# Turning weighted adjacency blocks by DMA transposes instead of on TensorE, in a GNN kernel

## The chip, the cores and the metric

The kernel runs on one core of a Trainium2 chip. The metric is the device time in microseconds (us). A core has five engines that run their own instruction streams and wait for one another on semaphores: PE (TensorE, matrix products), DVE (VectorE), ACT (ScalarE), POOL (GpSimd) and SP (SyncE, which here only issues DMAs).

## The reference

There are 3125 nodes with 256 features and 50000 edges, sorted by destination. `src` is uniform, `dst` is skewed to low numbers.

```
edge_index = stack([src, dst])
h  = segment_sum(edge_weight[:, None] * x[dst], src)     # first layer, weighted
x  = layernorm(x + h @ W0.T + b0)
for 5 layers:                                            # unweighted, mean over neighbours
    agg = segment_sum(out[src], dst) / max(deg, 1)
    out = relu((0.1 * x0 + 0.9 * agg) @ W1)
x  = layernorm(x + out)
```

## The kernel before, in words

Nodes stand in NB = 25 blocks of 128. The kernel turns the edge list into dense adjacency matrices, once with weights (for the first layer) and once with counts (for the five others), and then does everything with matmuls in f16, with high and low parts where more accuracy is wanted.

*Head.* SP loads the edge arrays as 98 rows of 512: 97 full rows in one DMA (line 306) and the rest of 336 in another (line 307). DVE waits for all of them (line 616), splits the indices and finds for each window of 16 destinations the chunks of 128 edges that it takes. PE then makes y = x W0^T block by block (lines 426 and 437).

*Windows.* A destination block d has WPB = 8 windows of 16 nodes, 200 in all. A window needs one step of Q = 2 chunks and, where the edges are dense, further steps. For a step POOL makes scalars (407), DVE makes one-hot rows (710, 712, 716), ACT scales them by the weights (491, 494), and PE multiplies them (915 for counts, 918 and 921 for weights, six matmuls to a step) into banks of PSUM. At the window's end ACT copies the weights' high part to `wadj` and the counts to `adj` (503, 506), and DVE writes the low part of the weights (698). Two sides of PSUM alternate from window to window.

*Pairs.* When a block's `wadj` is whole it has to be turned, since the first layer sums over the other index. The 25 source blocks go in 13 pairs. For a pair PE transposes four 128x128 tiles into PSUM (931), ACT copies them to `wadjT` (515), PE multiplies them with y, three matmuls to a block (941), and DVE adds the result to `h` (724). Up to LAG = 22, block d-1's pairs are spread between block d's windows by the list PAIRS. The loop over these takes two blocks at a time. For want of space in SBUF, where y is laid over the still unused part of `adj`, blocks 23 and 24 do their windows first and all their pairs after, and so do the pairs of block 22.

*After.* DVE and ACT do the layernorm of h, SP has loaded W1 when the windows no longer need the table (semaphore tab_used), and stores h. ACT's first operation there is a copy of W1. PE then runs the five layers, mostly adjacency products (1026).

The order on each engine is written out by hand; nothing is planned by a program.

Of the kernel before, what the change touches and what calls it, by code (L numbers as in the profile page):

```python
# [4 lines left out]
def gnn_resnorm_kernel(  # L5
# [25 lines left out]
    P = 128  # L31
# [22 lines left out]
    G = 5  # L54
    assert NB % G == 0 and NB <= KM and KC == 2 and NW * WIN <= FAR and NCH - 1 + Q <= NCHP and LAYERS % 2 == 1

# [19 lines left out]
    BLOCK, WBLOCK, YBLOCK = NB * P * 2, 2 * NB * P * 2, 2 * D * 2  # L76
    LAG = (adj_end - adj_start - WBLOCK) // BLOCK - 1
    wadj1_start = adj_end - WBLOCK
    Y_IN = (wadj1_start - YBLOCK - adj_start) // BLOCK - 1
    y_start = wadj1_start - Y_IN * YBLOCK  # L80

    Y_GAP = WBLOCK // (YBLOCK // 2)
    y, y_end = place("y", (P, 2 * NB + Y_GAP, D), F16, y_start)

    def y_at(d):

        at_d = d * 2 + ((d + (32 - Y_IN)) >> 5) * Y_GAP
        return at_d if isinstance(at_d, int) else at_d.with_bounds(min_val=0, max_val=2 * NB + Y_GAP - 2)

    assert NB <= 32 and WBLOCK % (YBLOCK // 2) == 0 and LAG % 2 == 0 and WPB == 8  # L90
    for d in range(1, Y_IN + 1):
        assert y_start + (d - 1) * YBLOCK >= adj_start + (d + 1) * BLOCK
# [8 lines left out]
    wadj0, o = place("wadj0", (P, 2, NB, P), F16, y_end)  # L101
    wadj1, _ = place("wadj1", (P, 2, NB, P), F16, wadj1_start)
# [5 lines left out]
    wadjT, o = place("wadjT", (P, 2, 2, 2, P), F16, o)  # L108

# [4 lines left out]
    scal, o = place("scal", (P, 3, Q, 4), F32, o)  # L114
    assert o <= h_start
# [27 lines left out]
    identh, _ = place("identh", (P, P), F16)  # L143
# [13 lines left out]
    lo_rows, key_rows = [t for t, _ in lo_rows], [t for t, _ in key_rows]  # L157
    tab, o = place("tab", (P, NCHP, 4), F32, o)
    iota_key, o = place("iota_key", (P, NB, WIN), F16, o)
    assert o <= nc.sbuf_usable_end  # L160
# [22 lines left out]

    x1_dram = nc.dram_tensor("x1_scratch", [P, NB, D], F32).ap()
# [6 lines left out]
    CNT, WGT, TRB, L0B = 0, 2, (4, 7), 5  # L191
# [5 lines left out]
    PAIRS = [range(0,1),range(1,3),range(3,5),range(5,7),range(7,9),range(9,11),range(11,13),range(0)]  # L197
    trh = [ps[:, bank, :].bitcast(F16).rearrange("p (s h c) -> p s h c", s=4, h=2)[:, 0:2] for bank in TRB]

    def sem(name):  # L200
# [26 lines left out]
    wadj_turned, wadjT_copied, l0_done, l0_added = (  # L227
        sem(n) for n in ("wadj_turned", "wadjT_copied", "l0_done", "l0_added"))
# [5 lines left out]
            cnt_copied: 2, wgt_copied: 2, wgt_hi: 1, wadj_turned: 1, wadjT_copied: 1, l0_done: 1, l0_added: 1}  # L234
# [63 lines left out]
    with nc.Block() as block:  # L298

        @block.sync  # L300
        def _(sp):

            sp.wait_ge(raw_cleared, 3)
            for raw, given in ((dst_raw, dst), (src_raw, src), (wgt_raw, edge_weight)):
                full = (NR - 1) * ROW
                sp.dma_start(raw[0:NR - 1, :], given[0:full].rearrange("(r e) -> r e", e=ROW)).then_inc(edges_in, 16)
                sp.dma_start(raw[NR - 1:NR, 0:REST], given[full:E].rearrange("(r e) -> r e", r=1)).then_inc(edges_in, 16)
# [4 lines left out]
            sp.dma_start(bias[:], b0.rearrange("(o d) -> o d", o=1).broadcast_to([P, D])).then_inc(bias_in, 16)  # L312

# [42 lines left out]
        def _(pool):  # L356
# [56 lines left out]
            with pool.Fori(0, NB) as d:  # L413
                windows = load_block(pool, regs, d, True)
                for k in range(WPB):
                    window_scalars(d * WPB + k + 1, d * (WPB // 2) + (k + 1) // 2, 1 - k % 2, windows[k])
            for q in range(Q):
                pool.wait_ge(scal_ready[0][q], NWP // 2 + 1)
# [49 lines left out]
        def _(act):  # L468
            start(act, hi_split, z_hi, cnt_copied, wgt_hi, wadjT_copied)
# [7 lines left out]
            for i in range(NB + 1):  # L477
                if i < NB:
                    split_item_hi(i, i % G)
                if i > 0:  # L480
                    keep_item_hi(i - 1, (i - 1) % G, y[:, y_at(i - 1):y_at(i - 1) + 2].rearrange("p c f -> p (c f)"))
# [17 lines left out]
            def copy_window(d, slot, column, pair, side, end):  # L499
# [3 lines left out]
                nc.scalar.activation(wadj[slot][:, 0, :, bass.ds(column, WIN)],  # L503
                                     ps[:, WGT + side, 0:NB * WIN].rearrange("p (b j) -> p b j", j=WIN),
                                     ACT.Copy).then_inc(wgt_hi, 1)
                nc.scalar.activation(adj[:, d * 2 + column // HALF, :, bass.ds(column % HALF, WIN)],
# [3 lines left out]
            def copy_pair(d, q):  # L510
                n = min(2, NB - 2 * q)
                act.wait_ge(wadj_turned, count(wadj_turned, d * NPAIR + q + 1))

                act.wait_ge(l0_done, count(l0_done, d * NPAIR + max(q - 1, 0)))
                nc.scalar.activation(wadjT[:, q % 2, 0:n], trh[q % 2][:, 0:n], ACT.Copy).then_inc(wadjT_copied, 1)  # L515

            def block_windows(d, slot, lagging):
                if lagging:

                    act.wait_ge(l0_done, count(l0_done, (d - 1) * NPAIR))  # L520
                windows = load_block(act, regs, d)
                for k in range(0, WPB, 2):
                    for side, window in ((0, windows[k]), (1, windows[k + 1])):
                        pair = d * (WPB // 2) + k // 2
                        if lagging:

                            copy_window(d, slot, (k + side) * WIN, pair, side, window[0])
                            weight_rows(pair + side, 1 - side, window)
                        else:
                            weight_rows(pair + side, 1 - side, window)  # L530

                            copy_window(d, slot, (k + side) * WIN, pair, side, window[0])
                        if lagging:
                            for q in PAIRS[k + side]:
                                copy_pair(d - 1, q)


            weight_rows(0, 0, load_first(act, regs))
            block_windows(0, 0, False)
            with act.Fori(0, LAG // 2) as two:  # L540
                for s in (1, 2):
                    block_windows(two * 2 + s, s % 2, True)
            for q in range(NPAIR):
                copy_pair(LAG, q)
            with act.Fori(LAG + 1, NB) as d:
                block_windows(d, 0, False)
                for q in range(NPAIR):
                    copy_pair(d, q)

            act.wait_ge(w1_in, 16)  # L550
            act.wait_ge(wgt_copied, count(wgt_copied, NW))
            act.wait_ge(rows_used[0][Q - 1], NWP // 2 + 1)
# [42 lines left out]
        def _(dve):  # L595
# [19 lines left out]
            dve.wait_ge(edges_in, 6 * 16)  # L615
# [71 lines left out]
            for i in range(NB + 1):  # L687
                if i < NB:
                    split_item_lo(i, i % G)
                if i > 0:  # L690
                    keep_item_lo(i - 1, (i - 1) % G, y[:, y_at(i - 1):y_at(i - 1) + 2].rearrange("p c f -> p (c f)"))
# [4 lines left out]
            def weights_lo(w, slot, column, side):  # L696
                dve.wait_ge(wgt_hi, count(wgt_hi, w + 1))
                nc.vector.tensor_tensor(out=wadj[slot][:, 1, :, bass.ds(column, WIN)],  # L698
                                        in0=ps[:, WGT + side, 0:NB * WIN].rearrange("p (b j) -> p b j", j=WIN),
                                        in1=wadj[slot][:, 0, :, bass.ds(column, WIN)],  # L700
                                        op=ALU.subtract).then_inc(wgt_copied, 1)
# [19 lines left out]
            def add_pair(d, q):  # L721
                n = min(2, NB - 2 * q)
                dve.wait_ge(l0_done, count(l0_done, d * NPAIR + q + 1))
                nc.vector.tensor_tensor(out=h[:, 2 * q:2 * q + n, :],  # L724
                                        in0=ps[:, L0B + q % 2, 0:n * D].rearrange("p (b c) -> p b c", c=D),
                                        in1=h[:, 2 * q:2 * q + n, :], op=ALU.add).then_inc(l0_added, 1)

            def block_windows(d, slot, lagging):
                windows = load_block(dve, regs, d)
                for k in range(0, WPB, 2):  # L730
                    w = d * WPB + k
                    for side, window in ((0, windows[k]), (1, windows[k + 1])):

                        onehot_steps(d * (WPB // 2) + k // 2 + side, 1 - side, window)
                        weights_lo(w + side, slot, (k + side) * WIN, side)
                        if lagging and k + side > 0:
                            for q in PAIRS[k + side - 1]:
                                add_pair(d - 1, q)
                if lagging:
                    for q in PAIRS[WPB - 1]:  # L740
                        add_pair(d - 1, q)


            onehot_steps(0, 0, load_first(dve, regs))
# [318 lines left out]
```

## Time and profile before

| | us |
|---|---|
| median of 3 runs | 1660.83 (1660.13 to 1665.27) |
| the profiled execution's own time | 1663.19 |
| its span | 1661.4 |

| engine | busy us | share |
|---|---|---|
| PE | 1473.8 | 89% |
| DVE | 979.3 | 59% |
| ACT | 757.3 | 46% |
| POOL | 169.9 | 10% |

The DMA queues moved 28768 packets, 41.74 MB, a mean of 25 GB/s. The mean granted clock of PE was 0.971 of its full speed. The share of an engine is a mean over the head, the windows and the layers, which have different limits; the rows below are therefore by stretch. A line such as L724 is a line of the kernel. "Idle before" is the time in which the engine stood before the instructions of a group, with what ended most of it.

### The profile page before, as it was taken

What the parts mean: (1) busy time and instruction counts of PE and PEld (TensorE: products, weight loads), DVE (VectorE), ACT (ScalarE), POOL (GpSimd) and SP (SyncE); (2) the same over time, 40 slices, a digit from 0 to 9 for tenths busy, and PEclk for the clock granted to TensorE, in tenths of its full rate; (3) what the DMA queues carried; (4) which work ended last, traced back from release to release, by engine and by line L of the source; (5) the groups of instructions that cost most, each with busy time, mean ns of one, the idle gap of its engine ahead of it and who ended that gap; (6) DMA issues with size and microseconds to landing.
All of it is one profiled execution on the core that took longest, in us unless ns stands there. A gap on an engine that the chain in (4) does not pass through costs nothing.

```text
span 1661.4 us, 35863 instructions
## 1 busy us (share of the span) xinstructions
PE 1473.8 (89%) x9672; PEld 890.4 (54%) x9673; DVE 979.3 (59%) x2971; ACT 757.3 (46%) x2012; POOL 169.9 (10%) x711
## 2 busy tenths in 40 slices
PE   0677899999998998898746999999999999999996
PEld 0432556656566666666434455555555555555553
DVE  2666789889888988888675777322222222223444
ACT  0367889889888988887743111111111111110000
POOL 1322222222211111111100000000000000000000
PEclk9999999999999999999877999999999999999998
DMA  3000000000000000000013100111111101112112
GB/s 101 1 1 1 1 2 1 2 2 1 2 2 2 2 1 2 2 2 1 1 54 113 32 23 23 34 34 34 34 34 34 30 22 33 34 51 96 34 34 94
DMA packets 28768, 41.74 MB, mean 25 GB/s; under 512 B 1695, under 2 KB 27539, under 8 KB 28470
## 3 DMA queue, kind: packets, MB, share of 16 engines
q1 hardware_dynamic: 28598, 39.98, 7.5%
q14 instruction: 126, 1.03, 0.2%
q8 instruction: 44, 0.72, 0.2%
HBM read 30.21 MB, written 9.77 MB: 24 GB/s over the span
## 4 chain that ended last, share of the span: by engine, by line
PE 74%; DVE 11%; issue 7%; ACT 3%; DVEq 1%; DMA 1%; POOLq 1%; SPq 1%; ACTq 0%; POOL 0%
PE ps L1026 39%; PE ps L941 10%; PE ps L1000 5%; PE ps L918 5%; PE ps L915 5%; PE ps L921 5%; PE ps L931 4%; DVE h L724 2%; DVE lo_rows L710 2%; DVE key_rows L712 1%; DMA wgt_raw<-in_edge_weight 1%; ACT lo_rows L491 1%; ACT wadj L503 1%; DVE lo_rows L716 1%; PE ps L437 1%
## 5 line engine op out<-in xcount | busy, mean ns | idle before, releaser
L1026 PE MATMUL ps<-adj,xs 128*128 128x448 f16 x3500 | 677.5, 354 | 12.4 <-DVE xs L783 12.4
L1026 PEld LDWEIGHTS ps<-adj,xs 128*128 128x128 f16 x3500 | 343.7, 98 | 324.9 <-issue 16.5
L915 PE MATMUL ps<-key_rows,lo_rows 128*128 128x400 f16 x666 | 228.3, 343 | 47.6 <-DVE key_rows L712 44.9
L585 ACT ACTIVATE hT<-x0T 128x448 f16<-128x448 f32 x70 | 40.4, 577 | 488.6 <-DVE x0T L834 488.6
L491 ACT ACTIVATE lo_rows<-lo_rows,scal 128x128 f16<-128x128 f16 x666 | 239.0, 400 | 43.8 <-DVE lo_rows L710 43.2
L941 PE MATMUL ps<-y,wadjT 128*128 (+1 forms) x1875 | 241.9, 276 | 8.5 <-ACT wadjT L515 6.9
L918 PE MATMUL ps<-key_rows,lo_rows 128*128 128x400 f16 x666 | 228.6, 343 | 5.3 <-ACT lo_rows L491 4.3
L921 PE MATMUL ps<-key_rows,lo_rows 128*128 128x400 f16 x666 | 228.4, 343 | 1.0
L832 DVE TENSOR_TENSOR mean<-ps,inv 128x448 f32<-128x448 f32 x70 | 43.7, 625 | 310.4 <-PE ps L1026 306.2
L724 DVE TENSOR_TENSOR h<-ps,h 128x512 f32<-128x512 f32 (+1 forms) x325 | 203.5, 660 | 16.3 <-PE ps L941 15.7
L941 PEld LDWEIGHTS ps<-y,wadjT 128*128 128x128 f16 x1875 | 178.9, 99 | 60.3 <-ACT wadjT L515 14.7
L712 DVE TENSOR_SCALAR key_rows<-iota_key,scal 128x400 f16<-128x400 f16 x666 | 210.4, 316 | 0.0
L407 POOL TENSOR_TENSOR scal<-tab,win_key 128x4 f32 (+1 forms) x666 | 146.1, 221 | 600.7 <-ACT lo_rows L491 341.8
L710 DVE TENSOR_SCALAR lo_rows<-iota_lo,scal 128x128 f16<-128x128 f16 x666 | 165.1, 248 | 68.9 <-issue 29.8
L515 ACT ACTIVATE wadjT<-ps 128x512 f16<-128x512 f16 (+1 forms) x325 | 172.1, 575 | 14.4 <-PE ps L931 14.4
L698 DVE TENSOR_TENSOR wadj<-ps,wadj 128x400 f16<-128x400 f32 x200 | 114.0, 570 | 52.2 <-ACT wadj L503 49.5
L494 ACT ACTIVATE lo_rows<-lo_rows,scal 128x128 f16<-128x128 f16 x333 | 130.9, 393 | 0.0
L503 ACT ACTIVATE wadj<-ps 128x400 f16<-128x400 f32 x200 | 100.2, 501 | 65.8 <-PE ps L921 41.6
L915 PEld LDWEIGHTS ps<-key_rows,lo_rows 128*128 128x128 f16 x666 | 66.0, 99 | 111.4 <-DVE key_rows L712 53.8
L931 PE MATMUL ps<-identh,wadj 128*128 128x128 f16 x1250 | 102.3, 221 | 20.7 <-issue 18.8
L846 DVE SCALAR_TENSOR_TENSOR xs<-ps,xs 128x256 f16<-128x256 f32 x100 | 42.4, 424 | 110.8 <-ACT xs L589 110.8
L931 PEld LDWEIGHTS ps<-identh,wadj 128*128 128x128 f16 x1250 | 85.2, 99 | 34.4 <-issue 29.9
(122 smaller groups left out, 948.7 us busy)
## 6 DMA issues: line engine op xcount, KB each, us to landing
x0T<-x0T_scratch SPq DMA_DIRECT2D x35, 448.0 KB, 3.8
inv<-inv_scratch SPq DMA_DIRECT2D x28, 224.0 KB, 3.8
x_scratch<-h SPq DMA_DIRECT2D x5, 640.0 KB, 2.9
x0T_scratch<-x0T_ring SPq DMA_DIRECT2D x25, 128.0 KB, 2.1
h<-x_scratch SPq DMA_DIRECT2D x1, 3200.0 KB, 10.1
h<-in_x SPq DMA_DIRECT2D x1, 3072.0 KB
result<-h SPq DMA_DIRECT2D x4, 384.0 KB
result<-h SPq DMA_DIRECT2D x3, 512.0 KB
```

The source lines that it names most:

```text
L407: nc.gpsimd.tensor_tensor(out=scal[:, s, q, :], in0=tab[:, chunk + q, :], in1=win_key[:, w, :], op=ALU.subtract).then_inc(scal_ready[s][q], 1)
L491: nc.scalar.activation(rows[:, q, 1, :], rows[:, q, 0, :], ACT.Copy, scale=scal[:, s, q, 2:3]).then_inc(wh_made[s][q], 1)
L515: nc.scalar.activation(wadjT[:, q % 2, 0:n], trh[q % 2][:, 0:n], ACT.Copy).then_inc(wadjT_copied, 1)
L710: nc.vector.tensor_scalar(rows[:, q, 0, :], iota_lo[:], scal[:, s, q, 1:2], None, ALU.is_equal).then_inc(lo_made[s][q], 1)
L712: nc.vector.tensor_scalar(key_rows[s][:, q], iota_key[:], scal[:, s, q, 0:1], None, ALU.is_equal).then_inc(key_made[s][q], 1)
L724: nc.vector.tensor_tensor(out=h[:, 2 * q:2 * q + n, :], in0=ps[:, L0B + q % 2, 0:n * D].rearrange("p (b c) -> p b c", c=D), in1=h[:, 2 * q ...
L915: nc.tensor.matmul(ps[:, CNT + side, 0:NB * WIN], lo_rows[s][:, q, 0, :], keys, start=first, stop=True, skip_group_check=True)
L918: nc.tensor.matmul(ps[:, WGT + side, 0:NB * WIN], lo_rows[s][:, q, 1, :], keys, start=first, stop=True, skip_group_check=True)
L921: nc.tensor.matmul(ps[:, WGT + side, 0:NB * WIN], lo_rows[s][:, q, 2, :], keys, start=False, stop=True, skip_group_check=True).then_inc(ro ...
L931: last = nc.tensor.transpose(trh[q % 2][:, b % 2, half, :], wadj[slot][:, half, b, :], identh[:])
L941: last = nc.tensor.matmul(to, wadjT[:, q % 2, b % 2, a, :], y[:, y_at(d) + c, :], start=(n == 0), stop=(n == 2))
L1026: last = nc.tensor.matmul(ps[:, AGG + n % 2 * 2 + k, 0:GW], xs[:, layer % 2, b, c, k * P:(k + 1) * P], adj[:, g * GH:(g + 1) * GH, b, :], ...
```

## The change

- `wadjT` is filled by DMA transposes from SP in place of PE transposes and ACT copies. A block is turned in eight pieces (PIECES: source blocks 0 to 3, then threes) into four slots.
- PE multiplies one piece of block d-1 at the head of each window of block d from window 2 on, ahead of its one-hot matmuls; the pieces 6 and 7 follow at windows 0 and 1 of block d+1. DVE adds one step later. Four banks of PSUM take the products in place of two.
- ACT always copies a window before it makes the next window's weighted rows. It waits at a block's start until the `wadj` of two blocks earlier has been turned.
- The lag now covers all blocks but the last. To make room, `wadj` is laid out (block, high/low, column), its second buffer lies at the start of `adj`, and the counts of blocks 0 and 1 are first kept further on in `adj`, stored to DRAM during block 1 and brought back after the last block.
- Windows 196 to 199, which hold no node, are left out.
- The edge arrays' 97 full rows are loaded as 96 and 1.

```diff
             for raw, given in ((dst_raw, dst), (src_raw, src), (wgt_raw, edge_weight)):
-                full = (NR - 1) * ROW
-                sp.dma_start(raw[0:NR - 1, :], given[0:full].rearrange("(r e) -> r e", e=ROW)).then_inc(edges_in, 16)
-                sp.dma_start(raw[NR - 1:NR, 0:REST], given[full:E].rearrange("(r e) -> r e", r=1)).then_inc(edges_in, 16)
+                even, full = (NR - 1) // 16 * 16, NR - 1
+                for r0, r1 in ((0, even), (even, full)):
+                    sp.dma_start(raw[r0:r1, :], given[r0 * ROW:r1 * ROW].rearrange("(r e) -> r e", e=ROW)).then_inc(edges_in, 16)
+                sp.dma_start(raw[full:NR, 0:REST], given[full * ROW:E].rearrange("(r e) -> r e", r=1)).then_inc(edges_in, 16)
...
+            sp.sem_inc(wadj_free, BIAS[wadj_free])
+            for d in range(NB):
+                sp.wait_ge(wgt_copied, count(wgt_copied, min((d + 1) * WPB, NWU)))
+                if d == 1:
+                    sp.wait_ge(cnt_copied, count(cnt_copied, 2 * WPB))
+                    sp.dma_start(adj_dram, adj[:, 2 * AWAY:2 * AWAY + 4].rearrange("p h b c -> p (h b c)")).then_inc(adj_spilled, 16)
+                for p, blocks in enumerate(PIECES):
+
+                    used = d * NB + PIECES[p - SLOTS][-1] + 1 - (0 if p >= SLOTS else NB)
+                    if used > 0:
+                        sp.wait_ge(l0_done, count(l0_done, used))
+                    sp.dma_start_transpose(
+                        wadjT[p % SLOTS][:, 0:len(blocks)].rearrange("p b h c -> p (b h) c"),
+                        wadj[d % 2][:, blocks[0]:blocks[-1] + 1].rearrange("p b h c -> p (b h c)"),
+                    ).then_inc(wadjT_ready[p % SLOTS], 16)
+                if d < NB - 1:
+                    for i in range(SLOTS):
+                        sp.wait_ge(wadjT_ready[i], 32 * (d + 1))
+                    sp.sem_inc(wadj_free, 1)
+            sp.wait_ge(adj_spilled, 16)
+            sp.dma_start(adj[:, 0:4].rearrange("p h b c -> p (h b c)"), adj_dram).then_inc(adj_back, 16)
...
-            def copy_pair(d, q):
-                n = min(2, NB - 2 * q)
-                act.wait_ge(wadj_turned, count(wadj_turned, d * NPAIR + q + 1))
-
-                act.wait_ge(l0_done, count(l0_done, d * NPAIR + max(q - 1, 0)))
-                nc.scalar.activation(wadjT[:, q % 2, 0:n], trh[q % 2][:, 0:n], ACT.Copy).then_inc(wadjT_copied, 1)
...
+            def block_windows(d, place_, slot, n):
                 windows = load_block(act, regs, d)
...
+                for k in range(n):
+                    pair, side = d * (WPB // 2) + k // 2, k % 2
+                    copy_window(place_, slot, k, pair, side, windows[k][0])
+                    weight_rows(pair + side, 1 - side, windows[k])
...
-            def block_windows(d, slot, lagging):
+            def block_windows(d, slot, n, before):
                 windows = load_block(dve, regs, d)
...
+                for k in range(n):
+                    pair, side = d * (WPB // 2) + k // 2, k % 2
+                    onehot_steps(pair + side, 1 - side, windows[k])
+                    weights_lo(d * WPB + k, slot, k * WIN, side)
+
+
+                    if k >= 3 and before >= 1:
+                        add_piece(d - 1, k - 3)
+                    elif k < 3 and before >= 2:
+                        add_piece(d - 2, k + 5)
...
-            def turn_weights(d, slot, q):
-
-                pe.wait_ge(wadjT_copied, count(wadjT_copied, d * NPAIR + max(q - 1, 0)))
-                for b in range(2 * q, min(2 * q + 2, NB)):
-                    for half in range(2):
-                        last = nc.tensor.transpose(trh[q % 2][:, b % 2, half, :], wadj[slot][:, half, b, :], identh[:])
-                last.then_inc(wadj_turned, 1)
...
+            def multiply_piece(d, p, rows=P):
+                pe.wait_ge(wadjT_ready[p % SLOTS], d * 32 + 16 * (p // SLOTS + 1))
+                for b in PIECES[p]:
+                    q = b // 2
+                    if b % 2 == 0:
+
+                        added = q - 3 if q >= 4 else (NPAIR - 1 - q) // 4 * 4 + q + 1 - NPAIR
+                        added = d * NPAIR + added
+                        if not isinstance(added, int) or added > 0:
+                            pe.wait_ge(l0_added, count(l0_added, added))
+                    to = ps[:, L0B + q % 4, (b % 2) * D:(b % 2 + 1) * D]
                     for n, (a, c) in enumerate(((0, 0), (0, 1), (1, 0))):
...
+                        last = nc.tensor.matmul(to, wadjT[p % SLOTS][0:rows, b - PIECES[p][0], a, :], y[0:rows, d * 2 + c, :],
                                                 start=(n == 0), stop=(n == 2))
...
+                for k in range(n):
                     w = d * WPB + k
...
+                    if k >= 2 and before >= 1:
+                        multiply_piece(d - 1, k - 2)
+                    elif k < 2 and before >= 2:
+                        multiply_piece(d - 2, k + 6)
+                    window_products(w + 1, d * (WPB // 2) + k // 2 + k % 2, 1 - k % 2, windows[k])
...
+            for p in range(n - 2, WPB):
+                multiply_piece(NB - 2, p)
+            for p in range(WPB):
+                multiply_piece(NB - 1, p, HALF)
```

## Rows read from the trace of the kernel before

**Rows 1.** Stretches: start:end, length, busy PE, PEld, DVE, ACT, POOL; clock, DMA, GB/s.

```profile
0.00:29.89 29.89, 0.00 (x0) 0.01 (x1) 1.21 (x7) 1.30 (x2) 5.74 (x20) 1.00 0.33 105
29.89:125.45 95.56, 61.07 (x360) 34.98 (x360) 61.53 (x210) 41.60 (x120) 27.48 (x72) 1.00 0.04 12
125.45:176.50 51.05, 38.89 (x181) 14.81 (x180) 34.80 (x159) 38.11 (x106) 12.19 (x60) 1.00 0.00 1
176.50:217.50 41.00, 37.38 (x258) 21.67 (x257) 32.99 (x132) 33.71 (x96) 9.63 (x44) 1.00 0.00 1
217.50:729.80 512.30, 472.28 (x3738) 323.37 (x3737) 445.04 (x1535) 449.94 (x1233) 102.09 (x454) 0.97 0.01 2
729.80:752.10 22.30, 21.14 (x175) 14.92 (x174) 20.69 (x67) 20.24 (x54) 3.94 (x18) 0.93 0.00 1
...
773.50:786.70 13.20, 11.57 (x125) 9.99 (x125) 8.64 (x14) 7.44 (x13) 0.00 (x0) 1.00 0.01 1
...
850.60:1661.40 810.80, 762.47 (x4321) 427.12 (x4321) 313.82 (x675) 99.11 (x233) 0.00 (x0) 0.97 0.14 45
```

**Rows 2.** Timeline of one-step windows in block 21: start us, us, engine, line, operation.

```profile
734.17 1.47 PE L941 MATMUL ps<-y,wadjT 128*128 x12
...
735.48 0.61 PE L931 MATMUL ps<-identh,wadj 128*128 128x128 f16 x8
...
735.92 0.33 PE L915 MATMUL ps<-key_rows,lo_rows 128*128 128x400 f16 x1
...
736.94 1.47 PE L941 MATMUL ps<-y,wadjT 128*128 x12
...
737.22 0.50 ACT L503 ACTIVATE wadj<-ps 128x400 f16<-128x400 f32 x1
...
738.24 1.28 DVE L724 TENSOR_TENSOR h<-ps,h 128x512 f32<-128x512 f32 x2
...
738.58 0.40 ACT L494 ACTIVATE lo_rows<-lo_rows,scal 128x128 f16<-128x128 f16 x1
```

**Rows 3.** Timeline of the start: SP's DMA issues and who comes after them.

```profile
4.22 7.58 SPq L307 DMA_DIRECT2D src_raw<-in_src  x1
...
12.33 7.62 SPq L307 DMA_DIRECT2D wgt_raw<-in_edge_weight  x1
...
21.26 11.88 SPq L311 DMA_DIRECT2D h<-in_x  x1
29.89 0.43 DVE L617 TENSOR_SCALAR src_lo<-src_raw 98x512 int32<-98x512 int32 x1 [25.97 <-DMA wgt_raw<-in_edge_weight]
...
52.17 1.09 PE L426 MATMUL ps<-identf,h 128*128 128x128 f32 x4 [3.45 <-DVEq L680]
```

**Rows 4.** DMA issues: count, KB each, median us from issue to landing.

```profile
x0T_scratch<-x0T_ring SPq DMA_DIRECT2D x25, 128.0 KB, 2.1
h<-x_scratch SPq DMA_DIRECT2D x1, 3200.0 KB, 10.1
```

**Rows 5.** Groups of instructions in blocks 2 to 20: busy us, mean ns | idle before.

```profile
L724 DVE TENSOR_TENSOR h<-ps,h 128x512 f32<-128x512 f32 x228 | 147.2, 679 | 2.5 <-PE ps L941 2.0
...
L515 ACT ACTIVATE wadjT<-ps 128x512 f16<-128x512 f16 x228 | 124.2, 591 | 0.6 <-PE ps L931 0.6
L710 DVE TENSOR_SCALAR lo_rows<-iota_lo,scal 128x128 f16<-128x128 f16 x454 | 112.4, 248 | 34.3 <-issue 27.5 <-PE ps L921 4.8
...
L698 DVE TENSOR_TENSOR wadj<-ps,wadj 128x400 f16<-128x400 f32 x153 | 87.0, 569 | 30.5 <-ACT wadj L503 28.1
...
L931 PE MATMUL ps<-identh,wadj 128*128 128x128 f16 x950 | 76.1, 221 | 17.0 <-issue 17.0
```

**Rows 6.** Timeline of bare windows in block 23.

```profile
787.96 0.48 ACT L503 ACTIVATE wadj<-ps 128x400 f16<-128x400 f32 x1
...
790.24 0.48 ACT L503 ACTIVATE wadj<-ps 128x400 f16<-128x400 f32 x1
```

**Rows 7.** The page's costliest group.

```profile
L1026 PE MATMUL ps<-adj,xs 128*128 128x448 f16 x3500 | 677.5, 354 | 12.4 <-DVE xs L783 12.4
```

More of the change, by code:

```diff
@@ L114, in gnn_resnorm_kernel @@
     scal, o = place("scal", (P, 3, Q, 4), F32, o)
+    wadjT = []
+    for i in range(2):
+        t, o = place(f"wadjT{i}", (P, len(PIECES[i]), 2, P), F16, o)
+        wadjT.append(t)
     assert o <= h_start
@@ L157, in gnn_resnorm_kernel @@
     lo_rows, key_rows = [t for t, _ in lo_rows], [t for t, _ in key_rows]
+    identh, _ = place("identh", (P, P), F16, outT_end)
     tab, o = place("tab", (P, NCHP, 4), F32, o)
     iota_key, o = place("iota_key", (P, NB, WIN), F16, o)
+    for i in range(2, SLOTS):
+        t, o = place(f"wadjT{i}", (P, len(PIECES[i]), 2, P), F16, o)
+        wadjT.append(t)
     assert o <= nc.sbuf_usable_end
@@ new lines, in wadj_place_free @@
+            def wadj_place_free(d):
+                act.wait_ge(wadj_free, count(wadj_free, d - 1))
+            weight_rows(0, 0, load_first(act, regs))
+            for d in range(2):
+                block_windows(d, AWAY + d, d, WPB)
+            with act.Fori(1, NB // 2) as two:
+                for s in range(2):
+                    d = two * 2 + s
+                    wadj_place_free(d)
+                    if s == 1:
+                        act.wait_ge(adj_spilled, 16)
+                    block_windows(d, d, s, WPB)
@@ new lines, in _ @@
+            onehot_steps(0, 0, load_first(dve, regs))
+            for d in range(2):
+                block_windows(d, d, WPB, d)
+            with dve.Fori(1, NB // 2) as two:
+                for s in range(2):
+                    block_windows(two * 2 + s, s, WPB, 2)
+            n = NWU - (NB - 1) * WPB
+            block_windows(NB - 1, 0, n, 2)
+            for p in range(n - 3, WPB):
+                add_piece(NB - 2, p)
+            for p in range(WPB):
+                add_piece(NB - 1, p)
@@ L980, in _ @@
+            for d in range(2):
+                block_windows(d, WPB, d)
+            with pe.Fori(1, NB // 2) as two:
+                for s in range(2):
+                    block_windows(two * 2 + s, WPB, 2)
+            n = NWU - (NB - 1) * WPB
+            block_windows(NB - 1, n, 2)
+            for p in range(n - 2, WPB):
+                multiply_piece(NB - 2, p)
+            for p in range(WPB):
+                multiply_piece(NB - 1, p, HALF)
             pe.wait_ge(ones_made, 1)
-            pe.wait_ge(wadjT_copied, count(wadjT_copied, NB * NPAIR))
+            pe.wait_ge(adj_back, 16)
```

184 lines of the change are left out of this document (58 added, 126 removed).

## The prediction

> **What bounds the kernel now.** I read the stretches first, then the costs of single lines, then the order in time of one window, and the start and the DMA issues last.
>
> The stretches show the stages [rows 1]. The head ends at 29.89 us with PE and DVE idle. Tables and y = x W0^T take until 125.45. Windows run from there to 850.60, and the layers take 810.80 us more. The profiled execution took 1663.19 us: 1661.4 of span and 1.8 around it, 2.4 above the median 1660.83.
>
> The window stage, 725 us, is where the change works. In its long middle (blocks 2 to 20, 512.30 us) PE is busy 472.28, ACT 449.94 and DVE 445.04 [rows 1]: three engines are nearly full, so taking work from two leaves the third. The timeline says which one sets the pace [rows 2]. PE has no gap: twelve multiplications start at 734.17, eight transposes at 735.48, six one-hot matmuls at 735.92, and the next twelve at 736.94. A window with two pairs is therefore 1.31 + 0.44 + 1.02 = 2.77 us, all PE. That is the bound to be lifted.
>
> Behind it, blocks 22 to 24 are worse. At 773.50 the lag ends and pairs run alone for 13.20 us [rows 1], then windows run alone, and so on twice more.
>
> **The change part by part.**
>
> *Edges.* Three DMAs of 97 rows become DMAs of 96 and 1. SP stands 7.58 and 7.62 us in the two issues of REST behind a 97-row copy, and DVE starts only at 29.89, released by the last of these loads [rows 3]. Nine issues in place of six at about 0.45 us (SP gets from the end of the stall at 11.80 to its next long issue at 12.33 in one such) end near 7 us; landing adds 2.1, that of a 128 KB DMA [rows 4]. DVE starts near 9.5: -20 us. Bounds: nothing, if 96 rows are no faster, and -21. I take -20. Next late would be x, behind the same queue: its tail's issue ends at 33.14, but PE wants x at 52.17 [rows 3]; both move up about as far, so x stays covered.
>
> The Trainium skill (DMA: Bandwidth & Descriptors, "Why a DMA increments its semaphore by 16 and not by 1") says that a copy uses the largest count of engines up to 16 that divides the slowest dimension, hence one engine for 97 rows and sixteen for 96. The 7.6 us stalls agree; by the rule the 20 us stands, without it the term could be nothing.
>
> *Middle, blocks 2 to 21.* 950 transposes and 228 two-block copies with their tails leave PE and ACT in the middle alone [rows 5]. PE keeps 1.02 for a one-step window plus nine matmuls at 0.11, about 2.0 us. ACT's loop is then the copy of a window after PE's last matmul, the rows of the next, and that matmul again: L503 at 737.22, L494 at 738.58 ending 738.98, a last matmul of 0.34 and some 0.1 to each release, about 2.2 to 2.3 us [rows 2]; the bare windows show 2.28 between copies (787.96, 790.24) [rows 6]. DVE loses nothing: two adds stay 1.28 us [rows 2]. Its 445.04 us over 152 windows are the new floor. On top stay the waits at the loop's turn, "issue" before L710, 27.5 us over the nine or ten turns of the middle, 2.9 each [rows 5]: the new loop also turns eleven times in all. Floor: 445 + 28 = 473, a gain of 39. The other bound is no gain, if adds (now one or two to a window, unevenly) and the wait for L503 (28.1 us before L698 [rows 5]) keep DVE idle as now. Of the 40 us of such idle time I keep a little over half: 19 blocks save 17, block 21 saves 1. Together -18 us.
>
> *Blocks 0 and 1.* No piece comes before block 1. The ACT order changes in block 0: the copy is put ahead of the next window's weights, where it can delay them by its length. 51.05 us [rows 1] holds more idle DVE than the middle. I take 0, bounds -2 and +8.
>
> *Blocks 22 to 24.* Now 98.5 us from 752.10 to 850.60 [rows 1]. After: block 22 and 23 lag at 20.8 each (DVE's 20.69 busy of block 21's 22.30 [rows 1] and hardly any idle), one loop turn of 2.9, four windows of block 24 at 2.6 (the last four windows hold no node): 10.4. Then 14 pieces. Each costs DVE 1.6 adds of 0.64, about 1.04, and PE 0.99: 14.6, plus about 3 for the first DMA of the last block. Sum 72.5: -26 us. Bounds: -32 (no DMA wait), and -10 if four slots must each wait out a round of DMA latency.
>
> *The transposes, the unknown.* A piece is three or four blocks, hi and lo, 128x768 or 128x1024 f16, 192 or 256 KB; 200 of them. Nothing in the trace transposes by DMA. From below: 128 KB SBUF to HBM lands in 2.1 us, and 3200 KB in 10.1, 0.3 us per 100 KB [rows 4], so some 3 us to landing and under 1 us of pace. From above: one engine's copy of 194 KB, 7.6 us [rows 3]. The code gives a piece four windows (slots), 10 us, between two uses, and the first piece of a block two to three windows, about 7 us, after its last weights. A latency of 3 to 6 us is hidden; what counts is the pace, which must stay under 2.6 us. Of the two ends I take the near one, for sixteen engines, because a piece has 128 partitions as the 2.1 us copy has: cost 0 while DVE hides it. Without that cover every 0.1 us of pace costs 20 us.
>
> The skill disagrees with itself here. VectorE: DVE Perf Modes ("The three transpose paths") gives 1309 ns for one 128x128 by DMA, which one after another would be 7.9 us for a piece of six; Advanced Engine Details and Errata ("X-Bar Transpose (TRN2)") says that transposes go as fast as ordinary DMAs. The first gives rival 2 below, the second my forecast; no row here decides.
>
> *What is added around.* Spill of 1.6 MB at block 1 (about 5 us by the 3200 KB row) ahead of that block's transposes: +1, bounds 0 and +4. Its way back and then w1 stand on SP behind the last transposes; ACT wants w1 before its first deviation. PE pauses 12.4 us there for the layernorm [rows 7], which hides the way back of 1.6 MB; ACT's deviation is part of that pause and may come late: +2, bounds 0 and +6. Transposes share the DMA engines with instruction loading at the loop's turns: +3, bounds 0 and +24 (2 us at each of 12 turns). Together +6.
>
> **Sum.** -20 - 18 + 0 - 26 + 6 = -58 from 1661.4, so a span of 1603, and against the median 1660.8 also 1603 us. I forecast 1603, own range 1580 to 1622.
>
> **The rivals.**
>
> 1. *Only head and tail gain.* The middle keeps its 2.77 per window because ACT's loop, uneven adds, or longer stalls at loop turns replace PE's load. For it: the 28.1 us before L698 are ACT's doing, and a further step costs DVE nearly what it costs PE (445 against 472). Against: the bare windows' 2.28. 1603 + 18 + 10 of instruction stalls = about 1631. Chance 0.20.
>
> 2. *The transposes bound the stage* (slower). Place: wait of PE for wadjT_ready at the head of a step. After block 0 (ends 156 with the head's gain) 200 pieces run at the DMA's pace S: the stage ends at 156 + 200 S + 8. It meets the old 850.6 at S = 3.43 us, the deciding point. At S = 4, 964: 1663 + 113 = about 1776 us. At the one-engine 7.6 us: 1684, so about 2496 us. For it: a transposed copy moves in short rows, and 200 x 192 KB = 39 MB is nearly the whole present DMA traffic (41.74 MB, in the table of the profile), in half the time; 7.6 exists in this trace. Against: DMA engines are idle in the middle (share 0.01 [rows 1]). Chance 0.13 for about 1776 and the neighbourhood, 0.05 for 2496.
>
> 3. *DVE quite full.* Middle -39, tail -32, head -21, around 0: -92, so 1569 us. For it: DVE may run one window ahead. Against: it never reached that in the middle now, 445 in 512. Chance 0.12.
>
> 4. *The DMA's pace is between 2.6 and 3.4*, or latencies show in part: 1630 to 1665. Chance 0.07.
>
> **How the numbers follow.** Forecast 0.43, rivals 0.20, 0.18, 0.12, 0.07. Something under 0.3% (5 us, about what a measurement of this kernel can tell from no change) is possible only in rival 4 and the edge of rival 2: 0.04. Slower by over 0.3%: 0.18. Faster: 0.78. The range 1568 to 1710 leaves out some 0.05 below and 0.14 above.
>
> **What would show it.** Right: DVE's L617 starts near 9.5 us; SP issues no copy of over 1 us in the head; in the middle PE busy about 80%, DVE above 90%, one-step windows 2.5 to 2.6 us apart at L698; PE's idle time before the multiplications under 20 us in all; the last add about 22 us after the last one-hot matmul. Wrong: PE's idle time before the multiplications released by DMA wadjT, with windows spaced at 3 us or more (rival 2); windows still 2.77 apart with ACT as releaser (rival 1); longer "issue" gaps at loop turns.

## The result, and the profile after

The changed kernel is slower: 1672.13 us (median of 15 runs) against 1662.56 for the kernel before (15 runs). The ratio is 1.0056, 95% interval 1.0044 to 1.0068. I had forecast 1603. The profiled execution has a span of 1667.6 us, 6.2 more than before.

Here are the stretches of the changed kernel, cut where its stages end (start:end, length, busy PE, PEld, DVE, ACT, POOL; granted clock, DMA share, GB/s).

```profile
0.00:7.51 7.51, 0.00 (x0) 0.01 (x1) 1.21 (x6) 1.30 (x2) 5.74 (x20) 1.00 0.35 93
7.51:102.59 95.08, 60.27 (x356) 34.71 (x356) 61.45 (x210) 41.34 (x119) 27.16 (x71) 1.00 0.12 37
102.59:154.24 51.65, 39.72 (x181) 15.05 (x180) 34.22 (x160) 36.38 (x107) 13.20 (x61) 1.00 0.06 12
154.24:192.58 38.34, 34.44 (x199) 17.39 (x198) 30.30 (x127) 27.96 (x83) 9.49 (x44) 1.00 0.26 72
192.58:771.38 578.80, 474.89 (x2915) 272.66 (x2914) 459.96 (x1602) 351.19 (x1029) 106.73 (x474) 0.95 0.31 58
771.38:831.10 59.72, 48.09 (x294) 28.51 (x294) 45.90 (x146) 32.64 (x94) 7.64 (x36) 0.91 0.35 64
831.10:856.72 25.62, 22.36 (x139) 15.70 (x136) 17.33 (x27) 1.26 (x5) 0.00 (x0) 0.74 0.66 162
856.72:1667.60 810.88, 762.95 (x4321) 427.02 (x4321) 313.77 (x676) 100.61 (x234) 0.00 (x0) 0.97 0.14 45
```

Read beside [rows 1], stage by stage:

| stage | before | after | difference | forecast |
|---|---|---|---|---|
| head, to the first window | 125.45 | 102.59 | -22.9 | -20 |
| blocks 0 and 1 | 92.05 | 89.99 | -2.1 | 0 |
| blocks 2 to 21 | 534.6 | 578.80 | +44.2 | -18 |
| block 22 to the last add | 98.5 | 85.34 | -13.2 | -26 |
| layers | 810.80 | 810.88 | +0.1 | +2 |

The forecast's other +4 us (spill, loop turns) lie in the blocks' stretches and are left out of the column. Blocks 2 to 21 lose 44.2 us, more than the 38.2 that head, first blocks and tail win together. Yet no engine is full there: PE is busy 474.89 of 578.80 us, DVE 459.96, ACT 351.19. ACT has indeed lost its copies, and the stage is bound by a wait. The groups of that stretch name it (busy us, mean ns | idle before, releasers):

```profile
L961 PE MATMUL ps<-y,wadjT 128*128 x1500 | 206.3, 287 | 88.7 <-DVE h L747 62.3 <-issue 24.0
...
L732 DVE TENSOR_SCALAR lo_rows<-iota_lo,scal 128x128 f16<-128x128 f16 x472 | 116.0, 246 | 56.6 <-PE ps L944 30.4 <-issue 26.1
```

The same group before, in the same blocks:

```profile
L941 PE MATMUL ps<-y,wadjT 128*128 x1500 | 192.1, 277 | 4.5 <-ACT wadjT L515 4.2 <-issue 0.3
```

Before, PE stood 4.5 us in all ahead of its multiplications. Now it stands 88.7 us there. Of these 24.0 are "issue", of which before 17.0 stood ahead of the transposes in blocks 2 to 20 [rows 5]. The new ones are the 62.3 released by L747, DVE's add. Over the whole run the list of PE's waits puts one to every block from 2 on:

```profile
PE ps L961 <- DVE h L747: 70.1, 23, 3.9
```

One of them in the timeline (start us, us, engine, line, operation), with block 16's windows 1 to 3 (blocks and windows are counted from 0):

```profile
619.96 1.15 PE L961 MATMUL ps<-y,wadjT 128*128 x9
620.16 0.50 ACT L541 ACTIVATE wadj<-ps 128x400 f16<-128x400 f32 x1 [0.96 <-PE ps L944]
...
620.82 0.56 DVE L720 TENSOR_TENSOR wadj<-ps,wadj 128x400 f16<-128x400 f32 x1
621.30 1.28 DVE L747 TENSOR_TENSOR h<-ps,h 128x512 f32<-128x512 f32 x2
...
622.09 0.33 PE L944 MATMUL ps<-key_rows,lo_rows 128*128 128x400 f16 x1
...
622.54 0.50 ACT L541 ACTIVATE wadj<-ps 128x400 f16<-128x400 f32 x1 [0.61 <-PE ps L944]
...
623.45 0.56 DVE L720 TENSOR_TENSOR wadj<-ps,wadj 128x400 f16<-128x400 f32 x1
623.93 1.01 DVE L747 TENSOR_TENSOR h<-ps,h 128x512 f32<-128x512 f32 x2
625.10 2.74 PE L961 MATMUL ps<-y,wadjT 128*128 x12 [2.68 <-DVE h L747]
627.63 0.54 PE L938 MATMUL ps<-key_rows,lo_rows 128*128 128x400 f16 x1
...
629.87 0.57 DVE L720 TENSOR_TENSOR wadj<-ps,wadj 128x400 f16<-128x400 f32 x1 [3.98 <-ACT wadj L541]
```

The reader is to follow four steps. PE multiplies piece 7 of block 14 at 619.96 and ends window 2 at 622.42. ACT copies that window at 622.54. DVE writes its low part at 623.45, and only then, by the order written for it, adds piece 7 (623.93 to 624.94). PE wants piece 0 of block 15 from 622.42 on, but starts at 625.10. Piece 7 ends with pair 12, which goes to bank 12 % 4 = 0, and piece 0 begins with pair 0, also bank 0. With 13 pairs on four banks these two stand next to each other. Everywhere else a bank comes round after four or five pairs, and its last add then lies at least two pieces back.

The wait costs twice. Behind the wait, the twelve multiplications take 2.74 us where such a group took 1.47 before [rows 2]: the granted clock has gone from 2.4 to 1.2 GHz. Such a stretch at 1.2 GHz begins at 18 of the 23 waits. In the stage the mean clock is 0.95 of full speed against 0.97 before. The low-part writes (L720) of these windows start 2.04, 2.63 and 6.42 us apart (618.78, 620.82, 623.45, 629.87), where one-step windows without the wait keep to 2.1 or 2.6.

The transposes are not what PE waits for. Only behind the last window does it wait for them, 2.5 us in all. They are short and well covered (count, median us from issue to landing):

```profile
wadjT<-wadj SPq DMA_TRANSPOSE x200, 2.7
```

### The profile page after: what moved, and what is told of

Same layout as the page of the kernel before. It is cut to its first block, busy times and chain, and to the rows that moved or that the text cites. A ratio compares the mean times of both kernels' runs of the same rounds, so it can differ in the third digit from the quotient of the medians.

```text
span 1667.6 us, 32047 instructions
## 1 busy us (share of the span) xinstructions
PE 1442.7 (87%) x8398; PEld 811.1 (49%) x8399; DVE 964.1 (58%) x2947; ACT 592.7 (36%) x1667; POOL 170.0 (10%) x703
## 4 chain that ended last, share of the span: by engine, by line
PE 69%; DVE 15%; issue 8%; ACT 4%; DVEq 2%; DMA 1%; ACTq 1%; POOLq 0%; POOL 0%; SPq 0%
PE ps L1034 39%; PE ps L961 7%; PE ps L941 6%; DVE h L747 5%; PE ps L1008 5%; PE ps L944 5%; PE ps L938 5%; DVE lo_rows L732 2%; DVE key_rows L734 2%; ACT lo_rows L528 1%; DVE lo_rows L738 1%; DVE wadj L720 1%; ACT wadj L541 1%; PE ps L474 1%; ACT adj L544 1%
## 5 line engine op out<-in xcount | busy, mean ns | idle before, releaser
L961 PE MATMUL ps<-y,wadjT 128*128 (+2 forms) x1875 | 261.1, 291 | 102.5 <-DVE h L747 70.1
L961 PEld LDWEIGHTS ps<-y,wadjT 128*128 128x128 f16 (+1 forms) x1875 | 184.8, 103 | 180.5 <-issue 130.7
L528 ACT ACTIVATE lo_rows<-lo_rows,scal 128x128 f16<-128x128 f16 x658 | 232.7, 398 | 44.0 <-DVE lo_rows L732 43.8
L938 PE MATMUL ps<-key_rows,lo_rows 128*128 128x400 f16 x658 | 226.1, 344 | 20.7 <-DVE key_rows L734 16.3
L941 PE MATMUL ps<-key_rows,lo_rows 128*128 128x400 f16 x658 | 225.9, 343 | 19.0 <-ACT lo_rows L528 10.1
L944 PE MATMUL ps<-key_rows,lo_rows 128*128 128x400 f16 x658 | 223.3, 339 | 1.0
L747 DVE TENSOR_TENSOR h<-ps,h 128x512 f32<-128x512 f32 (+1 forms) x325 | 204.3, 659 | 8.3 <-PE ps L961 8.2
L720 DVE TENSOR_TENSOR wadj<-ps,wadj 128x400 f16<-128x400 f32 x196 | 111.2, 567 | 76.1 <-ACT wadj L541 75.5
L531 ACT ACTIVATE lo_rows<-lo_rows,scal 128x128 f16<-128x128 f16 x329 | 129.3, 393 | 0.0
L941 PEld LDWEIGHTS ps<-key_rows,lo_rows 128*128 128x128 f16 x658 | 65.7, 100 | 98.9 <-ACT lo_rows L528 65.7
L938 PEld LDWEIGHTS ps<-key_rows,lo_rows 128*128 128x128 f16 x658 | 66.1, 100 | 94.9 <-issue 41.6
L544 ACT ACTIVATE adj<-ps 128x400 f32 (+1 forms) x196 | 97.7, 498 | 0.0
L944 PEld LDWEIGHTS ps<-key_rows,lo_rows 128*128 128x128 f16 x658 | 65.4, 99 | 57.4 <-DVE lo_rows L738 13.5
```

The source lines that it names most:

```text
L528: nc.scalar.activation(rows[:, q, 1, :], rows[:, q, 0, :], ACT.Copy, scale=scal[:, s, q, 2:3]).then_inc(wh_made[s][q], 1)
L531: nc.scalar.activation(rows[:, q, 2, :], rows[:, q, 0, :], ACT.Copy, scale=scal[:, s, q, 3:4]).then_inc(wl_made[s][q], 1)
L720: nc.vector.tensor_tensor(out=wadj[slot][:, :, 1, bass.ds(column, WIN)], in0=ps[:, WGT + side, 0:NB * WIN].rearrange("p (b j) -> p b j", j ...
L747: nc.vector.tensor_tensor(out=h[:, 2 * q:2 * q + n, :], in0=ps[:, L0B + q % 4, 0:n * D].rearrange("p (b c) -> p b c", c=D), in1=h[:, 2 * q ...
L938: nc.tensor.matmul(ps[:, CNT + side, 0:NB * WIN], lo_rows[s][:, q, 0, :], keys, start=first, stop=True, skip_group_check=True)
L941: nc.tensor.matmul(ps[:, WGT + side, 0:NB * WIN], lo_rows[s][:, q, 1, :], keys, start=first, stop=True, skip_group_check=True)
```

## The experiments

Each is timed against the kernel before, on one chip with the others of its group; the medians of the kernel before lay between 1662.05 and 1664.09 us.

**Other banks.** The pairs keep four banks, but so assigned that the add of a bank's last pair is at least two pieces back, at the block's turn too.

```diff
+    BANK = (0, 1, 2, 3, 0, 2, 1, 3, 2, 0, 1, 2, 3)
...
-                                            in0=ps[:, L0B + q % 4, 0:n * D]...
+                                            in0=ps[:, L0B + BANK[q], 0:n * D]...
...
-                        added = q - 3 if q >= 4 else (NPAIR - 1 - q) // 4 * 4 + q + 1 - NPAIR
+                        added = max(r for r in range(-NPAIR, q) if BANK[r % NPAIR] == BANK[q]) + 1
...
-                    to = ps[:, L0B + q % 4, (b % 2) * D:(b % 2 + 1) * D]
+                    to = ps[:, L0B + BANK[q], (b % 2) * D:(b % 2 + 1) * D]
```

> The changed kernel with another assignment of the 13 pairs to the four PSUM banks (0 1 2 3 0 2 1 3 2 0 1 2 3, the same for every block), and the waits on the adds to match; nothing else. Theory A (bank cycle): at window 2 of each block PE waits for the add of pair 12, which shared bank 0 with the next block's pair 0, and DVE makes that add only behind the copy of PE's previous window. PE's idle time before the multiplications released by DVE's add falls from 70.1 us (23 times) to under 10, the third window of a block from 4.8 to 8.4 us to about 3, and blocks 2 to 21 from 578.8 us to about 510: about 1598 us. Rival B (the transposes are late and hide behind it): the same idle time comes back released by the DMA, over 40 us of it, and the time stays above 1640. Rival C (clock): the half-clock stretches after each block's start come from elsewhere and stay, some 1625 us.

Measured: 1580.35 us, ratio 0.9499 (0.9481 to 0.9517). Blocks 2 to 21, then block 22 to the last window:

```profile
192.48:691.96 499.48, 454.38 (x2915) 262.38 (x2914) 458.74 (x1602) 351.49 (x1029) 106.57 (x474) 0.99 0.35 68
691.96:740.05 48.09, 43.35 (x294) 26.39 (x294) 45.85 (x146) 32.73 (x94) 7.71 (x36) 1.00 0.40 77
```

The same instructions in 499.48 us in place of 578.80, with DVE busy 458.74 as in the changed kernel and the clock at 0.99. PE is busy 454.38 us in place of 474.89 for the same matmuls: these 20.5 us I put down to the lower clock. Window 2 of a block (here 18) now reads:

```profile
606.83 0.51 ACT L542 ACTIVATE wadj<-ps 128x400 f16<-128x400 f32 x1 [0.61 <-PE ps L945]
607.06 1.55 PE L962 MATMUL ps<-y,wadjT 128*128 x12 [0.35 <-DVE h L748]
607.77 0.57 DVE L721 TENSOR_TENSOR wadj<-ps,wadj 128x400 f16<-128x400 f32 x1
608.26 1.01 DVE L748 TENSOR_TENSOR h<-ps,h 128x512 f32<-128x512 f32 x2
```

PE multiplies piece 0 at 607.06, before the add of piece 7 at 608.26. Theory A holds: over the whole run PE's waits for the add fall from 70.1 to 6.5 us. The gain is more than it said (1598), and the clock is part of it. B falls: the DMA releases 2.5 us of PE's waits, all behind the last window. C falls: the clock of the stage rose from 0.95 to 0.99 when the wait went.

**Pieces behind.** Banks as in the change; only PE's order differs.

```diff
+                    window_products(w + 1, d * (WPB // 2) + k // 2 + k % 2, 1 - k % 2, windows[k])
                     if k >= 2 and before >= 1:
                         multiply_piece(d - 1, k - 2)
                     elif k < 2 and before >= 2:
                         multiply_piece(d - 2, k + 6)
-                    window_products(w + 1, d * (WPB // 2) + k // 2 + k % 2, 1 - k % 2, windows[k])
```

> The changed kernel with each piece multiplied behind the one-hot matmuls of its window, not ahead of them; banks as they were. Theory A: PE has the products of a window to do while DVE makes the add, so the wait at window 2 shrinks by these 1 to 2 us, and ACT's copy no longer waits for the piece: about 1610 us. Rival B (transposes late): a gain too, since the piece is wanted 1 to 2 us later, but with the wait released by the DMA. If the position of the piece doesn't matter, 1670.

Measured: 1574.51 us, ratio 0.9469 (0.9453 to 0.9485), far below the 1610 that I expected. PE's waits for the add are 2.7 us in all; its largest in the windows is now the 30.4 us for key rows. So two edits that share nothing but this wait each end it. That the loss comes from multiplying *ahead* of the one-hot matmuls with these banks, and not from the banks alone, is shown by this run.

**Adds first.** DVE adds a piece at the head of its step, ahead of one-hot rows and low part.

```diff
                 for k in range(n):
                     pair, side = d * (WPB // 2) + k // 2, k % 2
+                    if k >= 3 and before >= 1:
+                        add_piece(d - 1, k - 3)
+                    elif k < 3 and before >= 2:
+                        add_piece(d - 2, k + 5)
                     onehot_steps(pair + side, 1 - side, windows[k])
                     weights_lo(d * WPB + k, slot, k * WIN, side)
-
-
-                    if k >= 3 and before >= 1:
-                        add_piece(d - 1, k - 3)
-                    elif k < 3 and before >= 2:
-                        add_piece(d - 2, k + 5)
```

> The changed kernel with DVE's adds of a piece at the head of its step, ahead of one-hot rows and the low part of the weights; banks as they were. Theory A: the add no longer waits for ACT's copy of the window and comes about 1.5 us earlier at window 2, so PE's wait falls from 3.0 us a block to 1 to 2 us: about 1630 us, unless the later one-hot rows cost as much elsewhere. Rivals B and C: no change, 1670.

Measured: 1587.17 us, ratio 0.9540 (0.9524 to 0.9556). This too removes nearly all of the loss, far more than I expected (1630). PE's waits for the add are 5.3 us in all. I had counted only the microseconds by which the add comes earlier. By the order of the code the add was the last link of a chain: PE ends the window, ACT copies it, DVE writes its low part, DVE adds, PE goes on. With the add first, it needs nothing of that window. In return DVE now waits 31.6 us for PE before the adds.

**Edges alone.** The kernel before with 96 + 1 rows.

```diff
-                full = (NR - 1) * ROW
-                sp.dma_start(raw[0:NR - 1, :], ...).then_inc(edges_in, 16)
...
+                even, full = (NR - 1) // 16 * 16, NR - 1
+                for r0, r1 in ((0, even), (even, full)):
+                    sp.dma_start(raw[r0:r1, :], ...).then_inc(edges_in, 16)
...
-            dve.wait_ge(edges_in, 6 * 16)
+            dve.wait_ge(edges_in, 9 * 16)
```

> The kernel before with only the edge arrays loaded as 96 + 1 full rows. Both theories: the head's gain is free of all the rest, 22 to 23 us less than before, 1639 us. Below 15 us it would be partly swallowed later.

Measured: 1641.39 us, ratio 0.9869 (0.9853 to 0.9886), 22.3 us less than before and the whole of the head's gain.

**Both: other banks and pieces behind.**

> The changed kernel with the new bank assignment and each piece behind its window's one-hot matmuls. Theory A (both edits break the same cycle, DVE is then the bound): no sum of the two gains of 83 and 89 us but little over the better one, 1570 to 1576 us, blocks 2 to 21 near 495 us with DVE busy about 440 of them. Rival D (they mend two different waits): under 1560 us.

Measured: 1575.97 us, ratio 0.9475 (0.9462 to 0.9489). The gains of 83 and 89 us don't add, and D falls. That alone would also follow from DVE's being the bound in all of these versions. That it was one wait is shown by the single edits: three that share nothing else took it from 70.1 to 6.5, 2.7 and 5.3 us. What DVE still waits for in blocks 2 to 21 (494.30 us long, DVE busy 458.66):

```profile
L733 DVE TENSOR_SCALAR lo_rows<-iota_lo,scal 128x128 f16<-128x128 f16 x472 | 116.0, 246 | 27.2 <-issue 25.8 <-PE ps L945 1.4
L721 DVE TENSOR_TENSOR wadj<-ps,wadj 128x400 f16<-128x400 f32 x161 | 91.2, 567 | 8.4 <-ACT wadj L542 7.2
```

Of the 36 idle us, 25.8 stand at the loop's turns and 7.2 are ACT's.

**Full rows in the last block.** The last block's 75 matmuls with 128 rows, on top of both.

```diff
-                multiply_piece(NB - 1, p, HALF)
+                multiply_piece(NB - 1, p)
```

> The same with all 128 rows in the matmuls of the last block, where the changed kernel takes 64 (the other rows of y are zero). Theory E (the half-filled array makes the granted clock fall in the tail): the last 75 matmuls keep 0.11 us in place of 0.21 and the tail ends 5 to 6 us earlier than in the run before it, DVE's adds then setting the pace. Rival F (the clock falls for the wait on the transposes ahead of them, or by chance): no difference beyond 1 us.

Measured: 1576.24 us, ratio 0.9481 (0.9468 to 0.9494), no difference to the run before it. PE's groups in the tail, the first two lines of the kernel with 64 rows, then the one with 128:

```profile
L962 PE MATMUL ps<-y,wadjT 64*128 64x256 f16 x75 | 14.8, 391 | 1.6 <-DMA wadjT<-wadj 1.6
L962 PE MATMUL ps<-y,wadjT 128*128 128x256 f16 x63 | 7.2, 273 | 1.7 <-DMA wadjT<-wadj 1.7
```

```profile
L962 PE MATMUL ps<-y,wadjT 128*128 128x256 f16 x130 | 15.6, 273 | 5.0 <-DMA wadjT<-wadj 4.9
```

With 64 rows a matmul takes 391 ns, with 128 rows 273: the clock stays up, as Theory E says. From the end of the one-hot matmuls to the last add the tail is 3.7 us shorter in the profiled executions; waits for the last transposes (4.9 us, 3.3 before) take some of what the matmuls win. But W1 does not come earlier, since SP loads it behind the last transposes. ACT's copy of it, here without and then with the edit, starts 1.2 us after the last add (762.08) and then 3.7 us after it (757.08):

```profile
763.31 0.63 ACT L576 ACTIVATE w1s<-w_raw 128x512 f16<-128x512 f32 x1 [27.64 <-DMA w_raw<-in_L_gnn_W]
760.77 0.63 ACT L576 ACTIVATE w1s<-w_raw 128x512 f16<-128x512 f32 x1 [26.43 <-DMA w_raw<-in_L_gnn_W]
```

From the last add to the end pass 810.9 us without the edit and 813.2 with it. Some 1.4 us of gain are left, too little for the timed runs.

**Full rows alone**, in the changed kernel.

> The changed kernel with all 128 rows in the matmuls of the last block and nothing else. Theory E: the granted clock stays up in the tail; 3 to 5 us less than the changed kernel (1672), 1667 to 1669. Rival F: no difference.

Measured: 1673.30 us, ratio 1.0064 (1.0049 to 1.0078): no gain in time, where I expected 3 to 5 us. In the changed kernel the granted clock is 1.2 GHz for 30.7 us from 843.50 on, over the 64-row matmuls and the layernorm behind them. Here it falls at 847.42, behind a wait of 2.31 us, and is back at 2.4 GHz at 850.84, while the matmuls still run. The tail is some 3.8 us shorter, but again W1 is late: its copy starts 4.4 us after the last add (861.56 for 857.20) in place of 1.0, and from the last add on it takes 813.5 us in place of 810.88. This edit tells nothing of the loss in blocks 2 to 21.

**Low rows on ACT** (WL_DVE = 0), on top of both and full rows.

```diff
-    WL_DVE = 1
+    WL_DVE = 0
```

> The same with ACT, not DVE, making the low weight rows of the first chunk of a step (0.16 us a step off DVE, 0.34 on ACT, which is busy about 60% there). Theory G (DVE's load is the bound): up to 329 x 0.16 = 53 us less, some 1520 to 1540. Rival H (the loop ACT copy, ACT rows, PE is as long as DVE's load, 2.3 against 2.4 us a window): no gain or a loss of 20 to 60 us, 1590 to 1630.

Measured: 1621.77 us, ratio 0.9748 (0.9733 to 0.9763), 46 us more than without. Rival H holds. (ACT was busy 71% of blocks 2 to 21, not about 60.) DVE's waits:

```profile
DVE wadj L721 <- ACT wadj L542: 56.8, 77, 1.8
DVE lo_rows L733 <- POOL scal L440: 50.8, 59, 2.4
```

A one-step window now takes 2.57 us, with ACT's copy as DVE's releaser, against 2.12 and 2.64 in turn, 2.38 on average. So DVE's load and ACT's loop are nearly level, and moving work from one to the other makes the other the bound.

**Every piece turned twice**, one after the other, on top of both.

```diff
+                    sp.dma_start_transpose(wadjT[p % SLOTS]..., wadj[d % 2]...).then_inc(first_done, 16)
+                    sp.wait_ge(first_done, 16 * (d * WPB + p + 1))
                     sp.dma_start_transpose(wadjT[p % SLOTS]..., wadj[d % 2]...).then_inc(wadjT_ready[p % SLOTS], 16)
```

> The first of these kernels (new banks, pieces behind) with every piece turned twice into the same slot, the second DMA issued when the first has landed. It takes the cover away from the transposes. By the prediction's own formula the stage ends at 154 + 200 S + 8; with S = 2.7 to landing plus 1.2 for an issue, 3.9 us: 942 us, so about 1755 us, and PE's multiplications are released by the DMA. If a latency of two DMAs still hid, some 1575.

Measured: 1860.68 us (a single run, with the kernel before at 1664.09). SP's issues for block 15, during the windows of block 16:

```profile
699.08 1.29 SPq L337 DMA_TRANSPOSE wadjT<-wadj  x1
701.89 1.21 SPq L342 DMA_TRANSPOSE wadjT<-wadj  x1
703.15 1.29 SPq L337 DMA_TRANSPOSE wadjT<-wadj  x1
706.00 1.21 SPq L342 DMA_TRANSPOSE wadjT<-wadj  x1
707.25 1.30 SPq L337 DMA_TRANSPOSE wadjT<-wadj  x1
```

The pace is 4.1 us to a piece, near the 3.9 expected, and the kernel is slower by far, as rival 2's mechanism says. PE waits 90.7 us for transposes before its multiplications. More of it comes another way: ACT waits 249.7 us, in 22 blocks, at the block's start until SP reports the `wadj` of two blocks earlier as turned, and DVE waits 213.0 us for ACT's copies. But 1755 was 106 us too low. From the first issue (149.24) to the last (1040.38) pass 891 us: 200 pieces make 820, 40 more than at 3.9, and some 3 us are added per block. Of these 1.7 stand between two blocks: from a block's last issue to the next one's first it is 2.93 us, where pieces of a block have 1.26 between them, since SP by its code waits there until all of the block has landed. My formula had no such term.

**Loops written out** on all engines, on top of both and full rows.

```diff
-            with pe.Fori(1, NB // 2) as two:
+            for two in range(1, NB // 2):
...
```

(PE's loop; those of ACT, DVE and POOL are written out in the same way.)

> The kernel with new banks, pieces behind and full rows in the last block, its loops over two blocks (and POOL's over blocks) written out straight on all engines. Theory I (the waits of 26 us on DVE that nothing releases belong to the jump at the loop's turn, which neither kernel can hide): 20 to 26 us less, 1550 to 1556. Rival J (loading the code is what takes the time, and straight code has more to load): the waits are spread instead, and the time stays at 1576 or grows.

Measured: 1557.27 us, ratio 0.9370 (0.9353 to 0.9388), the fastest version here and 19 us under the one with loops. Between 193 and 672 us DVE's row for the wait at the turn reads:

```profile
L733 DVE TENSOR_SCALAR lo_rows<-iota_lo,scal 128x128 f16<-128x128 f16 x474 | 116.5, 246 | 4.7 <-PE ps L945 4.2 <-issue 0.2
```

25.8 us of "issue" have become 0.2. The time is 1 us above Theory I's 1550 to 1556. Blocks 2 to 21 gain 18.5 us (475.8 for 494.3), less than the 25.8: DVE's waits for ACT's copies grow from 7.2 to 11.6. And W1's copy comes 5.0 us after the last add (744.4 for 739.4). Theory I holds, and J falls.

## Why the prediction was wrong

The direction was wrong and the time was 69 us off. One step cost 92 us (1672.13 against 1580.35 without it); the rest came out 23 us better than forecast.

*The step that failed: the middle.* I set its bounds as a gain of 39 and "no gain, if adds and the wait for L503 keep DVE idle as now". The second was no bound: it assumed that the change could add no wait. The line `added = ...` of multiply_piece was in the diff, and it gives 0 for pair 0, that is: all 13 adds of the block before. Its term in the sum should have been, for each block, the time from the end of the window's matmuls to the add's end: ACT's copy 0.1 us later, DVE's low part, adds of 1.0 us. In block 16 PE's wait for it is 2.68 us; the 23 waits are 2.3 to 3.9 us long, 70.1 in all. The lower clock behind them came on top. Against the forecast's 516 us for blocks 2 to 21 the stage took 578.80. The bank experiment returns 79.3 us there and 11.6 in blocks 22 to 24 (59.72 to 48.09).

*No rival had it.* I gave the slower side to the transposes. Rival 2's mechanism is real, as the doubled transposes show, but its condition, a pace of 3.43 us or more, isn't met: landing takes 2.7 us (I had said some 3), an issue 1.21. The Trainium skill (VectorE: DVE Perf Modes, "The three transpose paths") gives 1309 ns for one 128x128 by DMA. Here six of them did not follow one another: 2.7 us from issue to landing, against the estimate of 7.9 worked out from that figure. What the Trainium skill says in Advanced Engine Details and Errata ("X-Bar Transpose (TRN2)"), that transposes are as fast as ordinary DMAs, lies near these numbers: 192 KB in 2.7 us beside 128 KB copied in 2.1 [rows 4].

*The rest of the middle held, and was too cautious.* With the wait gone blocks 2 to 21 take 499.5 (other banks) or 494.3 us (both edits), where I had 516: I kept a little over half of DVE's 40 us of idle time outside the loop's turns, but only 15 and 10 us of it were left. One sign was off: PE was to be busy about 80% there and is busy 91% (454.38 of 499.48). One-step windows take 2.12 and 2.64 in turn, as one or two adds fall into them; I had 2.5 to 2.6 on average. Without the missing term my 1603 stands against 1580, and rival 3's 1569 was nearer. These runs do not take the change apart further: how much of what blocks 2 to 21 gain without the wait (534.6 to 499.5) is due to the transposes, and how much to ACT's new order and the other places of the adds, stays open.

*Edges*: -22.9 measured for -20. DVE starts at 7.51 us, not 9.5, since nine issues end at 5.7. With the edges alone DVE starts at 7.62 us and the kernel is 22.3 us faster. The rule of the Trainium skill that the prediction cites (DMA: Bandwidth & Descriptors, "Why a DMA increments its semaphore by 16 and not by 1") agrees: 96 rows go without the stalls of 97.

```profile
5.48 0.25 SPq L317 DMA_DIRECT2D wgt_raw<-in_edge_weight  x1
...
7.51 0.43 DVE L639 TENSOR_SCALAR src_lo<-src_raw 98x512 int32<-98x512 int32 x1 [3.60 <-DMA wgt_raw<-in_edge_weight]
```

*Blocks 0 and 1*: -2.1 for 0; block 0 takes 0.6 us more (51.65) and block 1 takes 2.7 less. No run separates the copy put first, which I had thought of as the cost there.

*Blocks 22 to 24*: -13.2 for -26. Three of the waits lie there, and 64-row matmuls at the lower clock. Without the wait (the bank run) the stretch ends 75.3 us after block 22's start (691.96 to 767.29), near my 72.5.

*Around*: I had +6. W1 does land late (ACT's copy at 857.74, 1.0 us after the last add), but the layers take 810.88 for 810.80; it costs something only where the tail is shortened, 2.3 to 2.6 us in the runs with full rows. The loop's turns cost DVE 26.1 us, with the transposes beside them, and 27.5 before.

## What to carry to other kernels

When a change moves a consumer to the head of a step, write down for each of its waits which instruction of which step signals it, and what stands ahead of that one on its own engine; do it for the first and the last item of a round too, where a count like 13 over 4 buffers breaks the pattern. A bound of "no worse than now" holds only if no wait was added. If a buffer's return is the late link, another assignment of buffers or another order adds no work; here either was worth over 5% of the time. And when a stage is made shorter, see what is loaded for the next one: here W1's load took most of what the full rows won.

## What the runs showed of the hardware

- Leaving loops: at each of ten turns of a two-block loop DVE stood for 2.0 to 2.9 us with nothing to wait for, 25.8 in all. Written out straight, the same code lost 0.2 us in all to this, and the kernel's time fell by 19 us.
- TensorE with 64 of 128 rows in use: back-to-back matmuls of 256 columns, behind a wait of 1.6 to 2.3 us, began 0.11 us apart; the granted clock fell to 1.2 GHz within their first 1.8 us, and all the others went on 0.21 apart. With 128 rows, in the same place, it stayed at 2.4 GHz in one run, and in two others it fell and came back while they ran.
- A DMA transpose of 128x768 f16 within SBUF: 1.21 us of SP's time and 2.7 us to landing, beside running matmuls; the matmuls kept their pace (six one-hot matmuls still 0.17 us apart).
